# Last stage of a graph layer: the second bias on VectorE, and the weights' transpose inside group 2

### Which function is being tuned?

```python
xn = _layernorm(x)
x = x + gnn(xn, ...) + mix(xn, ...)          # the stages before the last one
x = x + ffn(_layernorm(x), wr, br, w1, b1, w2, b2)

def ffn(x, wr, br, w1, b1, w2, b2):          # here one batch of 3750 nodes, 256 wide
    weights = x @ wr + br                    # one weight a node
    idx = top_k(weights, 3750 // 2)[:1874]   # the selected nodes
    h = gelu(x[idx] @ w1 + b1)               # 1024 wide
    y = (h @ w2 + b2) * weights[idx]
    return zeros_like(x).at[idx].set(y) + x
```

### What does the change do?

The bias b2 is loaded onto all partitions. The product of ones is gone from the second layer; instead VectorE adds `b2 * chosen` to `x_res`, tile by tile, after `chosen` is formed and before the update with y, and waits for these five adds before the updates. The transpose of the weights and its copy now stand inside group 2, after the transposes of group 3's input and before the second layer.

```diff
-            b2 = sb("b2", [1, DIM], f32, st)
-            ones = sb("ones", [1, P], f32, st)
+            b2 = sb("b2", [P, DIM], f32, st)
...
                         for o in range(t + 1 - OUT_TILES, t + 1):
+                            dve.scalar_tensor_tensor(x_res[:, o], b2[:], chosen[:, o:o + 1], x_res[:, o],
+                                                     ALU.mult, ALU.add).then_inc(tail_step, 1)
+                        done[0] += OUT_TILES
+                        dve.wait_ge(tail_step, done[0])
+                        for o in range(t + 1 - OUT_TILES, t + 1):
                             dve.wait_ge(y_ready, o + 1)
                             dve.scalar_tensor_tensor(y_all[:, o], y_all[:, o], chosen[:, o:o + 1], x_res[:, o],
                                                      ALU.mult, ALU.add).then_inc(out_ready, 1)
...
-                sp.dma_start(b2[:], a["b2"]).then_inc(small_in, 16)
+                sp.dma_start(b2[:], a["b2"].partition_broadcast(P)).then_inc(small_in, 16)
...
                     if more:
                         evacuate(g + 1)
+                    if weights:
+                        act.wait_ge(wt_psum, 1)
+                        nc.scalar.copy(weight_t[:], psum[0:NODE_TILES, 7, 0:P]).then_inc(wt_ready, 1)
...
-                group(2, part=2)
-                act.wait_ge(wt_psum, 1)
-                nc.scalar.copy(weight_t[:], psum[0:NODE_TILES, 7, 0:P]).then_inc(wt_ready, 1)
+                group(2, part=2, weights=True)
...
                     if more:
                         transposes(g + 1)
+                    if weights:
+                        pe.wait_ge(tail_step, marks["weight"])
+                        nc.tensor.matmul(psum[0:NODE_TILES, 7, 0:P], weight[:], ident[:, 0:P], start=True, stop=True).then_inc(wt_psum, 1)
                     pe.wait_ge(h_ready, HID_TILES * g + HID_TILES)
...
-                        nc.tensor.matmul(psum[:, 4 + j % 2, 0:DIM], ones[:], b2[:], start=True, stop=False)
                         for c in range(HID_TILES):
                             last = nc.tensor.matmul(psum[:, 4 + j % 2, 0:DIM], hid[:, c, j * P:(j + 1) * P], w2[:, c],
-                                                    start=False, stop=(c == HID_TILES - 1))
+                                                    start=(c == 0), stop=(c == HID_TILES - 1))
...
-                for g in range(3):
-                    group(g)
-
-                pe.wait_ge(tail_step, marks["weight"])
-                nc.tensor.matmul(psum[0:NODE_TILES, 7, 0:P], weight[:], ident[:, 0:P], start=True, stop=True).then_inc(wt_psum, 1)
+                for g in range(3):
+                    group(g, weights=(g == 2))
```

More of the change, by code:

```diff
@@ L1309, in _ @@
                 dve.wait_ge(w_row_in, 16)
-                dve.wait_ge(ones_ready, 3)
+                dve.wait_ge(ones_ready, 2)
                 then(dve.memset(count[:], 0.0))
@@ L1355, in _ @@
             def _(pool):
-                pool.memset(ones[:], 1.0).then_inc(ones_ready, 1)
                 pool.memset(lower[:], 1.0).then_inc(ones_ready, 1)
-                pool.wait_ge(ones_ready, 2)
+                pool.wait_ge(ones_ready, 1)
                 pool.affine_select(out=lower[:], in_=lower[:], compare_op=ALU.is_gt, fill=0.0, base=0,
@@ L1378, in evacuate, with group @@
                         nc.scalar.copy(xft[:, :, j * P:(j + 1) * P], psum[:, j % 2, 0:2 * P].rearrange("p (k n) -> p k n", k=2)).then_inc(xf_ready, 1)
-                def group(g, more=True, root_of=None, part=None):
+                def group(g, more=True, root_of=None, part=None, weights=False):
                     for c in range(HID_TILES):
@@ L1423, in transposes, with group @@
                         last.then_inc(xf_psum, 1)
-                def group(g, more=True):
+                def group(g, more=True, weights=False):
                     pe.wait_ge(xf_ready, GROUP_TILES * g + GROUP_TILES)
@@ L1449, in _ @@
                 pe.wait_ge(small_in, 64)
-                pe.wait_ge(ones_ready, 3)
                 for g in range(3):
-                    group(g)
-                pe.wait_ge(tail_step, marks["weight"])
-                nc.tensor.matmul(psum[0:NODE_TILES, 7, 0:P], weight[:], ident[:, 0:P], start=True, stop=True).then_inc(wt_psum, 1)
+                    group(g, weights=(g == 2))
                 with pe.Fori(3, GROUPS - 1) as g:
@@ L1499 @@
         "w1": np.asarray(L0_ffn_w1), "w2": np.asarray(L0_ffn_w2),
-        "b1": np.asarray(L0_ffn_b1).reshape(HID_TILES, P).T, "b2": np.asarray(L0_ffn_b2).reshape(1, DIM),
+        "b1": np.asarray(L0_ffn_b1).reshape(HID_TILES, P).T, "b2": np.asarray(L0_ffn_b2).reshape(DIM),
     }
```

### Where does the old version spend its time?

The page is one execution under the profiler, slowest core; times in us unless marked ns, Lnnn a source line. Parts: engine busy times, 40 slices in busy tenths (PEclk is TensorE's granted clock), DMA queues, the critical chain, the costliest instruction groups (busy, mean ns, idle before and its releaser), DMA issues. The chain is left out here.

```text
span 1846.1 us, 23867 instructions
## 1 busy us (share of the span) xinstructions
PE 1570.2 (85%) x6596; PEld 1122.5 (61%) x6597; DVE 1303.4 (71%) x2737; ACT 499.9 (27%) x1201; POOL 970.3 (53%) x1022
## 2 busy tenths in 40 slices
PE   6999990677788787898989899988998999699998
PEld 4888880444456565565656566656666666466665
DVE  8446999676766676676767777765666655756996
ACT  2644440232322222222223222211111110333322
POOL 3434006577777777777777777757666671000000
PEclk9999995798989898899999999999999999799999
DMA  9965665344444343434443444324333330101000
GB/s 356 416 210 221 262 251 190 84 109 108 107 108 106 106 109 105 106 104 107 107 108 107 107 107 109 105 77 107 100 91 95 95 93 10 49 1 56 14 28 27
DMA packets 77240, 219.57 MB, mean 119 GB/s; under 512 B 30445, under 2 KB 37660, under 8 KB 71308
## 3 DMA queue, kind: packets, MB, share of 16 engines
q0 software_dynamic: 47552, 130.52, 26.2%
q1 hardware_dynamic: 25037, 54.49, 8.4%
q10 hardware_dynamic: 4608, 34.08, 4.5%
HBM read 164.82 MB, written 54.21 MB: 119 GB/s over the span
## 5 line engine op out<-in xcount | busy, mean ns | idle before, releaser
L726 POOL DMA_INDIRECT rows_mem<-features,feat_idx x945 | 899.3, 952 | 466.3 <-issue 281.7
L1085 PE MATMUL psum<-rows_mem,work 128*128 128x260 f32 x2760 | 739.8, 409 | 84.3 <-DVE rows_mem L822 46.0
L1085 PEld LDWEIGHTS psum<-rows_mem,work 128*128 128x128 f32 x2760 | 520.0, 199 | 224.7 <-DVE rows_mem L822 68.0
L822 DVE TENSOR_TENSOR rows_mem<-rows_mem,psum 128x3900 f32<-128x3900 f32 x63 | 264.2, 4194 | 0.0
L836 DVE SCALAR_TENSOR_TENSOR work<-psum,block_base,dst_f 128x1920 f32<-128x1920 f32 x92 | 203.6, 2213 | 36.9 <-issue 36.5
L591 PE MATMUL psum<-rows_mem 128*128 128x260 f32 x960 | 226.2, 391 | 1.8 <-ACT rows_mem L493 1.3
L591 PEld LDWEIGHTS psum<-rows_mem 128*128 128x128 f32 x960 | 182.4, 194 | 28.9 <-ACT rows_mem L493 1.5
L1133 PE MATMUL psum<-work,misc 128*128 128x512 f32 x240 | 122.6, 635 | 4.5
L1432 PE MATMUL psum<-xft,w 128*128 128x384 f32 x320 | 112.2, 511 | 8.3 <-ACT hid L1390 7.8
L1443 PE MATMUL psum<-w,hid 128*128 128x256 f32 x480 | 111.6, 386 | 0.0
L981 ACT COPY pass_t<-psum 4x256 f32<-4x256 f32 x63 | 22.8, 362 | 301.2 <-PE psum L1050 301.2
(11 more groups left out here) (211 smaller groups left out, 1774.7 us busy)
## 6 DMA issues: line engine op xcount, KB each, us to landing
features<-rows_mem ACTq DMA_DIRECT2D x30, 1040.0 KB, 5.0
heads_of_runs<-work SPq DMA_DIRECT2D x1, 15120.0 KB, 72.0
work<-heads_of_runs SPq DMA_DIRECT2D x9, 1680.0 KB, 8.3
rows_mem<-features,feat_idx POOLq DMA_INDIRECT x945, 2.8
out<-y_all SPq DMA_DIRECT2D x5, 640.0 KB
x_res<-in_x SPq DMA_DIRECT2D x1, 3072.0 KB, 13.4
acc<-in_edges SPq DMA_DIRECT2D x1, 2362.5 KB, 51.3
rows_mem<-in_conv ACTq DMA_DIRECT2D x2, 1040.0 KB, 8.1
```

The costliest lines, as they stand in the source:

```text
L726: pool.indirect_dma_start(out=rows[0:real, u, c], out_offset=None, in_=features, in_offset=bass.IndirectOffsetOnAxis(ap=feat_idx[0:real, n ...
L822: dve.tensor_tensor(row4, row4, hc(ex).rearrange("p h c -> p c h").unsqueeze(3).to_broadcast([P, CHUNK_COLS, HEADS, HEAD_COLS]), ALU.mult) ...
L1085: last = nc.tensor.matmul(psum[:, bank, 0:ROW], onehot[:, z, c], rows[:, u, c], start=(c == 0), stop=(c == CHUNK_COLS - 1))
```

### How fast was the old version?

| what | value |
|---|---|
| median of 3 runs | 1843.02 us |
| profiled execution, own time | 1847.97 us |
| its span in the profile | 1846.1 us |
| busy over the whole span | PE 85%, DVE 71%, ACT 27%, POOL 53% |
| share of the last chain, second layer (L1443) | 6% |
| first layer (L1432) | 6% |
| product of ones (L1441) | 1% |

### Faster or slower?

The kernel now needs 0.98% less time.

The changed kernel took 1824.8 us, the median of 4 runs (1820.6 to 1829.99), against 1843.53 us of the kernel before (4 runs): ratio 0.9902, 95% interval [0.988, 0.9925]. Forecast were 1828 us and a range of 1821 to 1835. The profiled execution took 1827.47 us, its span is 1825.5 us.

What follows compares the result with a forecast made beforehand. TensorE bounded the last stage before, VectorE would after: counting from 1661.1 + 150.5 + 13 = 1824.6 us, five updates to 1826.7, where the last update had ended at 1841.55. Gain about 15 us; predicted 1828 us, range 1821 to 1835.

Steps and rivals of the forecast that it cites:

- The size: Whole kernel: a gain of about 15 us, with 4 us of what TensorE saves lost.
- That VectorE would take over the end: Last stage: VectorE's selection ready at 1824.6 us, after TensorE is done at 1822.4; five updates follow, to 1826.7.
- The bias adds: Last stage: 30 added updates on VectorE, five taking 2.07 us plus a drain of about 0.1; six groups cost 13 us.
- The sum from the first count to the first of the last updates: VectorE, last stage: 150.5 us of old work without its 4.4 us wait, plus 13 us of bias adds.
- The price of a product of ones: TensorE, second layer: 0.62 us a tile removed, 30 times, 18.7 us; six before the weights' transpose, 3.7 us.
- The start of counting: VectorE's first count after the moved transpose: near 1661.1 us, 16.5 us earlier.
- The strongest way to no gain: A wait holds the transpose late: counting only 3.7 us sooner, time about 1840 us; chance of within 0.5% was 0.11.

### Why was the prediction right, and which term was short?

**The main cause.** The change gains 18 us (ratio 0.9902, [0.988, 0.9925]) because 30 one-row products are gone from TensorE, which set the end, and because VectorE, which sets it now, was started early enough to use that. Either half is worth little alone. With the transpose moved alone and the products kept, the ratio was 1.0002 [0.9986, 1.0017]: VectorE waited 15.54 us at one update for TensorE. With the products gone and the transpose left in its old place it was 0.9966 [0.9951, 0.9981], about 6 us: the last product was copied 17.1 us before VectorE's last updates. Both together gained 18 us, so the move is worth nothing before the products go and 10 to 12 us after (1834.74 against 1824.8 us, and the two ratios on 1841.23 us).

**The size.** Forecast was a gain of 15 us; the last stage fell by 17.9 us in the traces. The 3 us between are 1.2 us of the product of ones, whose price was put too low, 0.4 us of the stretch from the first count to the last updates, and 1.3 us of TensorE's clock, which the change did not cause. That leaves about 16.6 us of the stage for the change itself; the interval of the ratio, 14 to 22 us, holds either number.

**That VectorE would take over the end** was forecast, and happened: the last chain is 9% of the span on VectorE and 3% on TensorE, where it had been 13% on TensorE. TensorE's last copy starts at 1812.22 us, the last five updates only at 1818.94.

**The bias adds** were put at 13 us. Five took 2.07 us in the trace after, with 2.11 us from the start of the adds to the start of the updates, so what was estimated as a drain of 0.1 us a group was 0.04 us; six groups make 12.7 us. With the adds left out the kernel took 1815.5 us and the stage was 8.4 us shorter and not 12.7, since TensorE then ends last again. The sum from the first count to the first of the last updates, 150.5 + 13 = 163.5 us by the forecast, measured 1818.94 - 1655.86 = 163.1 us.

**The price of a product of ones was too small.** The forecast took for it the 0.62 us that the chain shows for the product, 18.7 us in 30 tiles. A tile fell from 4.28 to 3.45 us, 0.82 us, 24.7 us in all. The other 0.2 us lay behind the product, in the row of the second layer's products. A run in which the bias product had 128 rows of 1/128 in place of one row of ones divides the 0.82 us: it took 3.88 us a tile (1831.58 us for the kernel, where the kernel before took 1841.23 us), so 0.43 us was the product and 0.39 us the change between one row and 128, with weight loads idle for 0.33 us on either side of the one-row product; these waits lie in part beside products that still run, and so do not add up to the 0.39 us. The Trainium skill, "TensorEngine Tiling (Array Packing)", section "Tiling Modes", says that a change of tiling mode drains TensorE; the waits of 0.33 us at each change, and their absence with 128 rows, agree with that, though the trace names no mode, so that the time goes to such a drain is not shown. Because VectorE sets the end, the short term reached the time only through the six products ahead of the transpose, 6 x 0.2 = 1.2 us.

**The start of counting** was forecast at 1661.1 us and came at 1655.86, 5.2 us sooner. 2.7 us are the earlier start of the whole stage in that execution, 1.2 us the six products. 1.3 us are TensorE's clock: the last two blocks of the first layer of group 0 took 5.49 us at a granted clock of 0.50 before and 4.23 us at 0.67 after. With the bias adds left out, where TensorE has the same work as in the changed kernel, they took 5.49 us at 0.50 again, so the change is not the cause. From the copy of the transposed weights to the first count went 8.51 us, forecast were 8.45.

**The strongest way to no gain**, a wait that holds the transpose in its old place, did not occur: the transpose ran at 1646.91 us, the weights had been complete at 1634.98.

### What carries over to other kernels?

When two engines end close together, price the work taken from one by the engine that ends last afterwards: here TensorE gave up 24.7 us, and the stage, which VectorE ends, fell by 17.9, of which 1.3 were the clock. A reordering that is worth nothing alone can carry most of the gain once the other engine is shorter, so try the two together and each alone. The price of an instruction in a stream is the fall in the pitch of the stream, not its own row: look at the gaps that it opens in its neighbours.

### What did the runs show of the hardware that was not expected?

- A product with one row in both operands among products with 128 rows costs more than a full one: 0.82 us against 0.43 us a tile, and the kernel before took 1831.58 us instead of 1841.23 when those rows alone were changed.
- After the same idle of 5.3 us in group 0, TensorE's next 8 instructions came at a granted clock of 0.50, 1.2 GHz for the whole stretch, and took 5.49 us in four of the six kernels, the kernel before among them; in the changed kernel and with the transpose moved alone the mean was 0.67 and 0.66, a mix of 1.2 and 2.4 GHz, and they took 4.23 us. In group 1, after an idle of 2.4 us, the clock stayed at 1.00, 2.4 GHz, in three of the kernels (2.85 us for the same 8 instructions) and fell to a mean of 0.62 to 0.65 in the other three (4.26 to 4.54 us). Single traces of these kernels differ by up to 3 us for this alone.
